# Softmax stage of a graph network: four of ten steps multiplied by the source features on ScalarE

**Trace summary.** How to read it: one execution, slowest core, us unless ns; L and a number is a source line. 1 busy time by engine, 2 the same in 40 slices (tenths; PEclk the granted TensorE clock), 3 DMA queues, 4 the chain that set the end, 5 groups by cost and what they waited for, 6 DMA issues and landing times.

```text
span 11000.2 us, 112774 instructions
## 1 busy us (share of the span) xinstructions
PE 7663.4 (70%) x34167; PEld 3918.8 (36%) x34167; DVE 7854.9 (71%) x14034; ACT 967.3 (9%) x1540; POOL 8504.1 (77%) x5375
## 2 busy tenths in 40 slices
PE   0999885999935555555555555542899995788884
PEld 0454442555512222222222222220455553444442
DVE  2555551444439999999999999986688884577774
ACT  0111110000001111111111111111000000000000
POOL 5788885777768888888888888854788886688887
PEclk6999986999967777777777777775899997888886
DMA  1333331222215555555555555554322221333332
GB/s 34 97 97 95 86 82 35 61 62 65 64 30 168 168 168 168 168 168 168 168 168 168 168 168 168 168 154 144 115 73 73 74 82 29 97 90 89 89 89 49
DMA packets 501009, 1210.63 MB, mean 110 GB/s; under 512 B 244714, under 2 KB 281742, under 8 KB 480134
## 3 DMA queue, kind: packets, MB, share of 16 engines
q1 hardware_dynamic: 241732, 983.55, 28.3%
q0 software_dynamic: 223712, 118.77, 8.5%
q10 hardware_dynamic: 35440, 106.85, 3.1%
HBM read 415.09 MB, written 787.23 MB: 109 GB/s over the span
## 4 chain that ended last, share of the span: by engine, by line
POOL 36%; PE 30%; issue 18%; DVE 12%; DMA 2%; SPq 1%; ACT 0%; DVEq 0%; POOLq 0%; ACTq 0%
POOL arena L506 36%; PE PS L840 10%; PE PS L956 9%; PE PS L957 8%; DVE arena L1460 5%; DVE arena L1502 3%; PE PS L862 1%; PE PS L939 1%; DVE arena L1472 1%; DVE arena L1487 1%; DVE arena L1464 1%; DMA d_rel<-arena 1%; DMA d_nn<-arena 0%; SPq L304 0%; DVE arena L1484 0%
## 5 line engine op out<-in xcount | busy, mean ns | idle before, releaser
L840 PE MATMUL PS<-arena,TB 125*128 125x500 bf16 (+1 forms) x17325 | 4094.1, 384 | 140.5 <-DVE arena L1213 138.6
L506 POOL DMA_INDIRECT arena<-d_feat,srci x1650 | 3496.6, 2119 | 611.9 <-issue 471.0
L506 POOL DMA_INDIRECT arena<-d_h,srci x1584 | 2062.0, 1302 | 685.7 <-issue 472.8
L840 PEld LDWEIGHTS PS<-arena,TB 125*128 125x128 bf16 (+1 forms) x17325 | 1568.8, 100 | 2357.2 <-issue 976.5
L956 PE MATMUL PS<-arena,ident 125*125 125x512 f32 x1650 | 1079.5, 741 | 1629.8 <-DVE arena L1464 1629.4
L1224 DVE SCALAR_TENSOR_TENSOR arena<-arena,lane,PS 128x500 f32<-128x500 f16 x825 | 598.3, 725 | 1504.6 <-PE PS L840 1134.6
L506 POOL DMA_INDIRECT arena<-d_rel,irel x858 | 1209.4, 1410 | 423.9 <-issue 261.4
L506 POOL DMA_INDIRECT arena<-d_nn,srci x858 | 1216.9, 1418 | 352.1 <-issue 261.4
L1213 DVE TENSOR_SCALAR arena<-arena,lane 125x1500 bf16<-125x1500 f16 (+1 forms) x1848 | 1182.8, 698 | 197.0 <-PE PS L840 132.1
L1502 DVE TENSOR_TENSOR arena<-PS,arena 125x768 f32<-125x768 f32 (+1 forms) x1320 | 995.3, 817 | 195.2 <-PE PS L939 148.1
L956 PEld LDWEIGHTS PS<-arena,ident 125*125 125x125 f32 x1650 | 369.1, 236 | 2118.6 <-issue 2059.5
(11 more groups left out here) (259 smaller groups left out, 5046.8 us busy)
## 6 DMA issues: line engine op xcount, KB each, us to landing
d_soft_den<-arena SPq DMA_DIRECT2D x330, 560.0 KB
d_soft_num<-arena SPq DMA_DIRECT2D x330, 560.0 KB
d_soft_max<-arena SPq DMA_DIRECT2D x165, 1120.0 KB
arena<-d_pick SPq DMA_DIRECT2D x99, 750.0 KB
arena<-d_lane SPq DMA_DIRECT2D x99, 750.0 KB
d_x<-arena ACTq DMA_DIRECT2D x165, 241.7 KB
arena<-d_x SPq DMA_DIRECT2D x165, 241.7 KB
d_rel<-arena SPq DMA_DIRECT2D x50, 669.4 KB
```

Source lines behind the costliest of these rows:

```text
L506: gp.indirect_dma_start(out=dst, out_offset=None, in_=table, in_offset=bass.IndirectOffsetOnAxis(ap=index, axis=0)).then_inc(S(sem), 16)
L840: ins = pe.matmul(PS[0:w, 2048 + (q % 3) * 512:2048 + (q % 3) * 512 + QW], TB[:, part, g * LANES * F:g * LANES * F + w], OH[L][i][:, g, at ...
```

**Starting point.**

| what | before |
|---|---|
| time, median of 3 runs | 10990.99 us (10984.53 to 10994.89) |
| profiled execution: time, span | 11001.98 us, 11000.2 us |
| PE busy | 7663.4 us (70%) |
| DVE busy | 7854.9 us (71%) |
| ACT busy | 967.3 us (9%) |
| POOL busy | 8504.1 us (77%) |
| 4500 to 5500 us, inside the stage: PE, DVE, ACT, POOL busy | 571.75, 956.85, 138.44, 852.21 us |
| same stretch: granted TensorE clock, share of full speed | 0.77 |

**Task.**

```python
w_m = (efeat @ W_msg + b_msg).reshape(E, in_f, -1)
w_a = (efeat @ W_attn + b_attn).reshape(E, in_f, -1)
h_src = feat[src][:, :, None]
e1 = w_m * h_src
e2 = w_a * h_src
seg_max = jax.ops.segment_max(e2, dst, num_segments=N)
ex = jnp.exp(e2 - seg_max[dst])
denom = jax.ops.segment_sum(ex, dst, num_segments=N)
attn = ex / denom[dst]
ft = jax.ops.segment_sum(e1 * attn, dst, num_segments=N)
return ft.sum(axis=1)
```

**Modification.** VectorE multiplies steps 0 to 5, in three groups of two, from PSUM banks 0 to 3. Steps 6 to 9 get a matmul each into bank 4 or 5, and ScalarE copies the bank to a new buffer PB with the gathered feature as a per-partition scale, 16 activations of 2x16 elements a step. These run one or two blocks ahead, between the exponentials. The numerators at the head of the sums go from step 8 down to 0, each behind its own exponential, instead of 0 to 8 behind all six. The edge features are loaded two blocks ahead instead of one.

```diff
-GROUPS = (3, 3, 3, 1)
+GROUPS = (2, 2, 2)
+NG3 = len(GROUPS)
+AT = sum(GROUPS)
+NA = B1 - AT
...
+        PB = ar(o, 3 * NA * 2 * CH).rearrange("p (s t a c) -> p s t a c", s=3, t=NA, a=2)
...
-                    gp.wait_ge(S("soft_prod"), 4 * (b - 2))
+                    gp.wait_ge(S("soft_prod"), NG3 * (b - 2))
+                    gp.wait_ge(S("soft_ap"), NA * (b - 2))
...
+            def scaled(b, s, k, t):
+
+                n = t - AT
+                act.wait_ge(S("soft_am"), NA * b + n + 1)
+                if n == 0:
+                    act.wait_ge(S(f"soft_g{s}"), 16 * B1 * (k + 1))
+                    if not isinstance(b, int) or b >= 3:
+                        act.wait_ge(S("soft_num"), 5 * (b - 2))
+                bank = PS[0:P, (4 + n % 2) * 512:(5 + n % 2) * 512].rearrange("p (a i o) -> p i a o", a=2, i=F)
+                for i in range(F):
+                    ins = act.activation(PB[:, s, n].rearrange("p a (i o) -> p i a o", i=F)[:, i], bank[:, i], ACT.Copy,
+                                         scale=GH[:, s, t, i:i + 1])
+                ins.then_inc(S("soft_ap"), 1)
...
+            def soft(b, s, k, first, left):
+                if left >= 1:
+                    for t in range(AT + 1, B1):
+                        scaled(b + 1, (s + 1) % 3, k + (s == 2), t)
                 for n in range(6):
+                    if n == 4 and left >= 2:
+                        scaled(b + 2, (s + 2) % 3, k + (s >= 1), AT)
                     act.wait_ge(S("soft_diff"), 6 * b + n + 1)
...
+            def products(b, s, k, g):
+
+                if g == 0:
                     pe.wait_ge(S(f"soft_x{s}"), 16 * (k + 1))
+                    if not isinstance(b, int) or b > 0:
+                        pe.wait_ge(S("soft_prod"), NG3 * b)
+                if g == 2:
+                    pe.wait_ge(S("soft_prod"), NG3 * b + 1)
...
+            def scalable(b, s, k, t):
+
+                n = t - AT
+                if n == 0:
+                    pe.wait_ge(S(f"soft_x{s}"), 16 * (k + 1))
+                if not isinstance(b, int) or NA * b + n >= 2:
+                    pe.wait_ge(S("soft_ap"), NA * b + n - 1)
+                pe.matmul(PS[0:P, (4 + n % 2) * 512:(5 + n % 2) * 512], XT[:, s, t * P:(t + 1) * P],
+                          W6[:, :], start=True, stop=True).then_inc(S("soft_am"), 1)
+
+            def soft(b, s, k, first, left):
+                ahead, k1 = (s + 1) % 3, k + (s == 2)
+                if left >= 1:
+                    products(b + 1, ahead, k1, 0)
+                    products(b + 1, ahead, k1, 1)
+                    for t in range(AT + 2, B1):
+                        scalable(b + 1, ahead, k1, t)
 
                 for n in range(6):
-                    if n == 5 and not last:
-                        products(b + 1, (s + 1) % 3, k + (s == 2), (2, 3))
+                    if n == 4 and left >= 2:
+                        scalable(b + 2, (s + 2) % 3, k + (s >= 1), AT)
+                    if n == 5 and left >= 1:
+                        products(b + 1, ahead, k1, 2)
...
+                if left >= 2:
+                    scalable(b + 2, (s + 2) % 3, k + (s >= 1), AT + 1)
...
+                    if AT <= n < B1:
+                        dve.wait_ge(S("soft_ap"), NA * b + n - AT + 1)
                     if n < B1:
+                        logits = XS[:, s, 1, n, :] if n < AT else PB[:, s, n - AT, 0, :]
...
             def sums(b, s):
 
+                def weigh(t):
+
+                    dve.wait_ge(S("soft_exp"), 6 * b + (B1 - t) // 2)
+                    rows = XS[:, s, 2, t:t + 2, :] if t < AT else PB[:, s, t - AT:t - AT + 2, 1, :]
+                    v.tensor_tensor(XS[:, s, 2, t:t + 2, :], rows,
+                                    XS[:, s, 1, t:t + 2, :], ALU.mult).then_inc(S("soft_num"), 1)
+
+                for t in range(B1 - 2, -1, -2):
+                    weigh(t)
+                    yield
                 dve.wait_ge(S("soft_exp"), 6 * b + 6)
-                for t in range(0, B1, 2):
-                    v.tensor_tensor(XS[:, s, 2, t:t + 2, :], XS[:, s, 2, t:t + 2, :],
-                                    XS[:, s, 1, t:t + 2, :], ALU.mult).then_inc(S("soft_num"), 1)
-                    yield
```

More of the change, by code:

```diff
@@ L203, in graph_layers @@
         SC = ar(o, 2 * CH).rearrange("p (a c) -> p a c", a=2); o += 2 * CH
+        PB_END = o + 3 * NA * 2 * CH
+        PB = ar(o, 3 * NA * 2 * CH).rearrange("p (s t a c) -> p s t a c", s=3, t=NA, a=2)
         CT = arena[:, o:o + 6 * P].rearrange("p (a c) -> p a c", a=6); o += 6 * P
@@ L212, in graph_layers @@
         W1B = arena[0:F + 1, o:o + 3 * CH].bitcast(bf16).rearrange("p (a c) -> p a c", a=3); o += 3 * CH
-        assert o <= AR, o
+        o = max(o, 32768)
+        assert PB_END <= o <= AR, o
         NODE = ar(0, 2 * 5 * ROW).rearrange("p (s j c) -> p s j c", s=2, j=5)
@@ L451, in soft @@
                 if not last:
-                    if not first or s == 2:
-                        sp.wait_ge(S("soft_mm"), 4 * (b - 1))
-                    features(b + 1, (s + 1) % 3)
+                    if not first or s >= 1:
+                        sp.wait_ge(S("soft_mm"), NG3 * b)
+                    features(b + 2, (s + 2) % 3)
                 if not first:
@@ L461, in _ @@
             features(0, 0)
+            features(1, 1)
             for s in range(3):
@@ L467, in _ @@
             for s in range(3):
-                soft(NB1 - 3 + s, s, THIRD - 1, False, s == 2)
+                soft(NB1 - 3 + s, s, THIRD - 1, False, s >= 1)
             store(NB1 - 2, 1, NB1 - 1)
@@ L706, in _ @@
             root("ln2")
-            def soft(b, s, k, first):
+            def scaled(b, s, k, t):
[14 more added lines that the diff above has]
+                        scaled(b + 1, (s + 1) % 3, k + (s == 2), t)
                 for n in range(6):
+                    if n == 4 and left >= 2:
+                        scaled(b + 2, (s + 2) % 3, k + (s >= 1), AT)
                     act.wait_ge(S("soft_diff"), 6 * b + n + 1)
@@ L719, in _ @@
             act.wait_ge(S("h_soft"), 1)
-            triples(soft, act.Fori)
+            for t in range(AT, B1):
+                scaled(0, 0, 0, t)
+            scaled(1, 1, 0, AT)
+            for s in range(3):
+                soft(s, s, 0, True, 2)
+            with act.Fori(1, THIRD - 1) as k:
+                for s in range(3):
+                    soft(3 * k + s, s, k, False, 2)
+            for s in range(3):
+                soft(NB1 - 3 + s, s, THIRD - 1, False, 2 - s)
             act.wait_ge(S("cd"), 2)
@@ L928, in _ @@
             pe.wait_ge(S("neg"), 1)
-            def products(b, s, k, which):
-                if 0 in which:
+            def products(b, s, k, g):
+                if g == 0:
                     pe.wait_ge(S(f"soft_x{s}"), 16 * (k + 1))
[L934 to L941, removed]
@@ L943, in soft @@
-            def soft(b, s, k, first, last=False):
-                if not last:
-                    products(b + 1, (s + 1) % 3, k + (s == 2), (0, 1))
+                    if not isinstance(b, int) or b > 0:
+                        pe.wait_ge(S("soft_prod"), NG3 * b)
+                if g == 2:
+                    pe.wait_ge(S("soft_prod"), NG3 * b + 1)
+                for n in range(GROUPS[g]):
+                    bank, t = 2 * (g % 2) + n, 2 * g + n
+                    ins = pe.matmul(PS[0:P, bank * 512:(bank + 1) * 512], XT[:, s, t * P:(t + 1) * P],
+                                    W6[:, :], start=True, stop=True)
@@ new lines, in products @@
+                ins.then_inc(S("soft_mm"), 1)
+            def scalable(b, s, k, t):
[6 more added lines that the diff above has]
+                          W6[:, :], start=True, stop=True).then_inc(S("soft_am"), 1)
@@ L955, in soft @@
                         t = B1 - 2 - 2 * n
-                        pe.matmul(bank, ident[0:P, 0:P], XS[:, s, 1, t:t + 2, :], start=True, stop=False)
+                        logits = XS[:, s, 1, t:t + 2, :] if t < AT else PB[:, s, t - AT:t - AT + 2, 0, :]
+                        pe.matmul(bank, ident[0:P, 0:P], logits, start=True, stop=False)
                         pe.matmul(bank, neg, XS[:, s, 0, t:t + 2, :], start=False, stop=True).then_inc(S("soft_diff"), 1)
@@ L960, in soft @@
                         pe.matmul(bank[:, 0:CH], neg, XS[:, s, 0, 0, :], start=False, stop=True).then_inc(S("soft_diff"), 1)
-            products(0, 0, 0, (0, 1, 2, 3))
+                if left >= 2:
+                    scalable(b + 2, (s + 2) % 3, k + (s >= 1), AT + 1)
+            products(0, 0, 0, 0)
+            products(0, 0, 0, 1)
+            for t in range(AT, B1):
+                scalable(0, 0, 0, t)
+            products(0, 0, 0, 2)
+            for t in (AT, AT + 1):
+                scalable(1, 1, 0, t)
             for s in range(3):
-                soft(s, s, 0, True)
+                soft(s, s, 0, True, 2)
             with pe.Fori(1, THIRD - 1) as k:
                 for s in range(3):
```

(15 more changed lines are left out.)

**Estimate beforehand.** A chain through TensorE closes each softmax block: 1.2 us gained, part taken back by gathers, leaves 1.0 us, 165 us over 165 blocks, so 10,826 us. Expected 10,830 us, 8 in 10 between 10,710 and 11,010.

**Effect.** The kernel now needs 1.5% less time.

| what | before | after |
|---|---|---|
| time, median | 10992.68 us (four runs, same chips as after) | 10822.49 us (10815.36 to 10829.27) |
| ratio after/before | | 0.9846, 95% interval 0.9829 to 0.9863 |
| profiled execution: time, span | 11001.98, 11000.2 us | 10819.57, 10817.5 us |
| mean length of a softmax block | 25.03 us | 23.95 us |
| 4500 to 5500 us: DVE, ACT busy | 956.85, 138.44 us | 900.36, 608.87 us |

The block length is the mean distance between the same instruction of VectorE in neighbouring blocks, about 160 of them between 3300 and 7300 us. It falls by 1.08 us, and 165 blocks of that are 178 us; the measured difference is 170 us.

What follows compares the result with a forecast made beforehand.

Steps and rivals of the forecast that it cites:

- the chain through TensorE: Softmax block, backward maxima to next maxima: 2.49 us behind the last product matmuls become about 1.3; gives 1.2 us a block.
- VectorE's other savings: Softmax block: eight products become six, 6.5 us to 4.1 us; most of that only empties VectorE.
- the gathers on GpSimd take 0.2 us back: Ten gathers a block wait only for VectorE's products, 0.75 us each block; they take back part, leaving 1.0 us.
- the bound: Block cut by more than 0.75 us: gathers bound it near 24.2 us, unless VectorE's new gaps make them quicker.
- ScalarE's 64 short activations: Softmax block: 0.2 to 0.25 us each, 13 to 16 us beside 3.5 us of exponentials, hidden.
- TensorE idles nearly as long before the differences: Before the difference matmuls: TensorE idled 9.90 us and will idle nearly as long, so the same slow first matmuls.
- The way to the other side: Activations at 0.30 us take 19.2 us, plus 7 us paced by TensorE's differences: block 26.3 us, 11,210 us; slower 0.14.

**Why the prediction came true in time, and what it missed.**

The change made the kernel 170 us faster, from 10,992.68 to 10,822.49 us (ratio 0.9846). The forecast was a gain of 1.0 us in each of 165 blocks, 165 us, and 10,830 us as the number given.

**Main cause.** Per block, the VectorE products that stand behind the last product matmuls fell from 2.49 to 1.29 us, and they lie on the chain that closes each of the 165 blocks. This was shown from both sides. Doubling the products behind those matmuls in the changed kernel brought the time back to 10,999.83 us. Doubling the products one group earlier, the same instructions, left it at 10,837.34 us, 15 us above the changed kernel. The gain reached the end only because the numerators now take the exponentials as they come: with the old order and all else changed the kernel took 10,974.37 us.

**The forecast that the chain through TensorE gives 1.2 us a block.** The size held. With half of the gathers left out in both kernels, the mean blocks are 25.03 and 23.89 us, 1.14 us apart, and the times differ by 187 us. In one block of each kernel, VectorE's part of the chain shrank by 1.20 us. The matmuls ahead of it grew by 0.34 us, some of it the one extra matmul for ScalarE, and the step from the last product matmuls to VectorE's start shrank by 0.22 us.

**The forecast that VectorE's other savings only empty it.** Right: its idle time ahead of the last products rose from 0.88 to 1.84 us a block, and that is where the extra products found room.

**The forecast that the gathers on GpSimd take 0.2 us back and would bound a block near 24.2 us.** This term was too large, and the bound was wrong. Leaving half of the gathers out of the changed kernel gains 28 us, but the same in the kernel before gains 11 us, so 17 us of the change's gain, 0.10 us a block, are lost to the gathers; in the steady blocks it is 0.06 us. The mean block is 23.95 us, under the bound. The bound took the mean gather of the kernel before (2136 ns) as fixed, and it is not: it was 2086 ns in the shorter block. GpSimd never waits for VectorE any more; the gathers' lateness arrives on ScalarE, in 39 waits of 4.4 to 5.5 us in 3000 us. The forecast had left open that VectorE's new gaps make the gathers quicker. The smaller chain and the smaller loss offset each other in part, 1.14 less 0.06 against 1.2 less 0.2.

**The forecast that ScalarE's 64 short activations, at 0.2 to 0.25 us each, 13 to 16 us a block beside 3.5 us of exponentials, are hidden.** They run at 0.18 us each (48 in 8.78 us), 11.7 us a block, and are hidden, but not for the reason given. The step that failed is to treat ScalarE as a sum of busy times. Its first step for the block after next waits for gathers ahead of the last two exponentials, and these start only behind it. The forecast gave the numerators' order no term. With the old order put back alone the kernel is 152 us slower, 0.92 us a block: about every seventh block waits some 5 us for such a late gather. In the kernel before, the new order alone is worth nothing (10,988.48 us, 1.5 us under its kernel before). So the two halves of the change are no sum: everything but the order gives 16 us, the order alone 2 us, within its interval, and both together 170 us. That the forecast number held rests on a part of the change that it did not price, and in this it was lucky.

**The forecast that TensorE idles nearly as long before the differences and begins them as slowly.** The slow start held, the idle time did not. In both kernels the first two matmuls of the differences take 2.06 or 2.07 us and later pairs 1.02 us. The granted clock is 0.50 of full speed, the level of 1.2 GHz, between 5026 and 5029 us before and between 5019 and 5021 us after; it is 1.00, 2.4 GHz, between 5033 and 5038 us before and 5024 and 5028 us after. TensorE had been idle for 9.90 us ahead of the slow matmuls before, and for 6.86 us after.

**The way to the other side,** activations of 0.30 us in a block paced by ScalarE, did not happen at 0.18 us. Its sum was slightly off: 19.2 and 7 us are 26.2 us, not 26.3, and would have given about 11,200 us.

**What to carry to other kernels.**

Find the last cross-engine wait of a repeated block and count only the work behind it: 1.3 us more of VectorE work cost 0.1 us a block on one side of such a wait and 1.1 us on the other. Before work is moved to an engine that runs in order, list what its new instructions wait for and what stands behind them in its queue; busy time alone does not show that a late input of the new work holds up the old. Let consumers take the results one by one in the order in which they are made, ahead of the late ones: where such a wait exists this was worth 152 us, and where it does not, nothing. An engine that is busy for the whole of a block need not bound it, if the length of its instructions follows another engine: here half of the gathers could go and the block lost 0.06 us.

**What the runs showed of the hardware.**

The time that GpSimd spends on a gather goes with what VectorE does meanwhile, and not smoothly. The timeline of the changed kernel, GpSimd's gathers and the VectorE instructions beside them:

```profile
4993.17 9.62 POOL L513 DMA_INDIRECT arena<-d_feat,srci  x1 [0.30 <-issue]
...
5001.23 1.51 DVE L1529 SCALAR_TENSOR_TENSOR arena<-arena 125x256 f32<-125x256 f32 x3
...
5002.66 2.48 DVE L1573 TENSOR_TENSOR arena<-PS,arena 125x512 f32<-125x512 f32 x4
...
5003.09 1.21 POOL L513 DMA_INDIRECT arena<-d_feat,srci  x1 [0.30 <-issue]
...
5010.85 1.69 POOL L513 DMA_INDIRECT arena<-d_feat,srci  x1 [0.31 <-issue]
```

A gather takes 1.21 us beside products read from PSUM and 1.69 us beside alternating maxima and numerators, and in most blocks one takes 8.56 or 9.62 us. The one shown ends at 5002.79, 0.05 us after the last VectorE instruction with two SBUF inputs (5001.23 + 1.51 = 5002.74). It is the rule: between 4000 and 7000 us, 120 gathers of the kernel before and 118 of the changed kernel take over 4 us, and each ends 0.03 to 0.06 us after the last such instruction ahead of products that read PSUM. The Trainium skill, "SBUF — State Buffer", section "Who interferes with whom", says that a VectorE instruction with two SBUF inputs contends with a GpSimd instruction that reads SBUF. The long gathers' ends agree with that. The same section infers that descriptor generation needs only the write interface and so escapes such a VectorE instruction. These gathers also read their indices from SBUF, so the trace does not tell which part of a gather is held up. Nor is the hold complete: behind a VectorE gap of 0.54 us at 3767 us the gathers went on at 1.21 to 1.81 us while VectorE ran the same instructions without a pause:

```profile
3774.83 0.74 DVE L1558 SCALAR_TENSOR_TENSOR arena<-arena 125x512 f32<-125x512 f32 x1
3774.84 1.21 POOL L513 DMA_INDIRECT arena<-d_feat,srci  x1 [0.30 <-issue]
3775.49 0.47 DVE L1529 SCALAR_TENSOR_TENSOR arena<-arena 125x256 f32<-125x256 f32 x1
...
3776.35 1.36 POOL L513 DMA_INDIRECT arena<-d_feat,srci  x1 [0.30 <-issue]
...
3778.01 1.81 POOL L513 DMA_INDIRECT arena<-d_feat,srci  x1 [0.31 <-issue]
```

Why one gather is held while another passes beside the same instructions was not tried and stays open.

Activations of 2x16 elements with a per-partition scale, back to back, start every 0.18 us (48 in 8.78 us), while their rows give a mean length of 554 ns each: for short instructions in a row, the mean length of a row is not their cost. The Trainium skill, "ScalarE: Activation LUTs", section "What ACT_TABLE_LOAD costs", gives 186 ns + 0.833 ns an element, about 93 ns more for a pointer operand and about 93 ns of overlap between neighbours. An estimate from that page is 0.21 us for each of 32 elements; the trace shows 0.18 us, and here the measurement decides.
